# Smaller first groups, a float32 first tile and moved weight loads in a recommendation tower on 8 cores

**Trace summary.** How to read it: one execution, slowest core, us unless ns; L and a number is a source line. 1 busy time by engine, 2 the same in 40 slices (tenths; PEclk the granted TensorE clock), 3 DMA queues, 4 the chain that set the end, 5 groups by cost and what they waited for, 6 DMA issues and landing times.

```text
span 212.0 us, 2630 instructions; the slowest of 8 cores (200.6 to 212.0 us)
## 1 busy us (share of the span) xinstructions
PE 171.8 (81%) x703; PEld 129.7 (61%) x703; DVE 140.4 (66%) x359; ACT 131.2 (62%) x462; POOL 113.5 (54%) x94
## 2 busy tenths in 40 slices
PE   0773009759869999579999599999799999999776
PEld 0562007447647778357778377777477787777564
DVE  0220026468496867586877968859999779889941
ACT  2113000787692759826879847779697799999111
POOL 4777730025676876947887976424433436456000
PEclk9999555999996999969999969999999999999958
DMA  5659392470000029930157000570000000000000
GB/s 125 149 141 262 106 165 53 94 167 6 3 3 1 2 30 183 200 90 3 18 113 164 2 3 14 108 163 2 3 0 2 0 0 0 5 0 0 0 2 0
DMA packets 11549, 12.61 MB, mean 59 GB/s; under 512 B 2970, under 2 KB 9876, under 8 KB 11534
## 3 DMA queue, kind: packets, MB, share of 16 engines
q1 hardware_dynamic: 10126, 12.11, 25.5%
q0 software_dynamic: 1408, 0.34, 2.2%
HBM read 11.87 MB, written 0.57 MB: 59 GB/s over the span
## 4 chain that ended last, share of the span: by engine, by line
PE 38%; issue 28%; DVE 17%; DMA 7%; ACT 4%; SPq 3%; POOL 2%; POOLq 0%; DVEq 0%
PE x_bank L377 10%; DVE scaled L536 8%; PE y_bank L401 7%; PE y_bank L402 7%; PE y_bank L403 6%; DVE scaled L528 6%; DMA near<-circle 4%; PE y_bank L354 3%; DVE pairs L221 3%; DMA sel_raw<-in_sel 2%; POOL scaled L316 2%; ACT scaled L470 2%; PE y_bank L451 1%; SPq L285 1%; SPq L284 1%
## 5 line engine op out<-in xcount | busy, mean ns | idle before, releaser
L470 ACT ACTIVATE scaled<-y_bank,x 128x128 f32<-128x128 f32 x432 | 117.4, 427 | 34.7 <-PE y_bank L403 33.9
L316 POOL TENSOR_TENSOR scaled<-scaled 128x512 f32<-128x512 f32 x45 | 57.9, 1286 | 53.0 <-DVE x L569 18.7
L401 PE MATMUL y_bank<-w_high,x_low 128*128 128x512 f32 (+1 forms) x160 | 74.9, 468 | 1.5 <-DVE x_low L579 1.5
L304 POOL DMA_INDIRECT emb<-in_table,idx x44 | 55.1, 1253 | 26.5 <-PE y_bank L403 17.0
L528 DVE SCALAR_TENSOR_TENSOR scaled<-y_bank,x,scaled 128x128 f32<-128x128 f32 x192 | 53.8, 342 | 23.1 <-PE y_bank L403 19.5
L402 PE MATMUL y_bank<-w_low,x_high 128*128 128x512 f32 (+1 forms) x160 | 64.4, 402 | 0.0
L403 PE MATMUL y_bank<-w_high,x_high 128*128 128x512 f32 (+1 forms) x160 | 63.9, 399 | 0.0
L536 DVE TENSOR_TENSOR scaled<-scaled 128x768 f32<-128x768 f32 (+3 forms) x97 | 51.4, 530 | 6.6 <-POOL scaled L316 4.4
L377 PE MATMUL x_bank<-pairs,w_parts 117*128 117x384 f32 (+3 forms) x84 | 34.0, 503 | 26.3 <-issue 13.8
L401 PEld LDWEIGHTS y_bank<-w_high,x_low 128*128 128x128 f32 x160 | 31.0, 194 | 12.1 <-DVE x_low L579 2.1
L377 PEld LDWEIGHTS x_bank<-pairs,w_parts 117*128 117x128 f32 (+1 forms) x84 | 17.1, 214 | 33.5 <-issue 28.1
(11 more groups left out here) (48 smaller groups left out, 50.4 us busy)
## 6 DMA issues: line engine op xcount, KB each, us to landing
pairs<-circle SPq DMA_DIRECT2D x8, 409.5 KB
w_raw<-in_w SPq DMA_DIRECT2D x9, 256.0 KB
pairs<-circle SPq DMA_DIRECT2D x4, 351.0 KB
wt<-in_W_top SPq DMA_DIRECT2D x2, 512.0 KB
w_parts<-in_w SPq DMA_DIRECT2D x1, 819.0 KB
emb<-in_table,idx POOLq DMA_INDIRECT x44, 3.4
near<-circle SPq DMA_DIRECT2D x12, 58.5 KB
pairs<-circle SPq DMA_DIRECT2D x2, 273.0 KB
```

What stands on the lines that cost most here:

```text
L304: pool.indirect_dma_start(emb[:, n * D:(n + 1) * D], None, a["table"], bass.IndirectOffsetOnAxis(ap=idx[:, n:n + 1].bitcast(U32), axis=0)) ...
L316: pool.tensor_tensor(scaled[:, t % 2, 12:16, :], scaled[:, t % 2, 12:16, :], scaled[:, t % 2, 16 + 4 * n:20 + 4 * n, :], ALU.add).then_inc ...
L401: pe.matmul(dst, low, w2_high[:, cols], start=True, stop=False)
L470: ins = act.activation(scaled[:, t % 2, MB * n + k, :], y_bank[:, q % RING, k * S:(k + 1) * S], ACT.Copy, scale=x0[:, g % 2, u * M + m:u * ...
```

**Timings so far.**

| | before |
|---|---|
| median of 3 runs | 215.18 us (213.69 to 217.84) |
| profiled execution: time, span of the slowest core | 213.81 us, 212.0 us (core 3) |
| spans of the other seven cores | 200.6 to 204.9 us |
| busy on core 3: PE, DVE, ACT, POOL | 81%, 66%, 62%, 54% |
| a layer 1 matmul, 256 columns, in core 3's 31.55 to 37.77 us: 14 pieces | 6.22 us |
| core 3's last sum, from the end of the last multiply-adds to the maximum | 198.40 to 203.53 us |
| granted clock of core 3 in 14 to 31, 31 to 40 and 198 to 212 us | 0.69, 0.64, 0.76 |

**Computes.**

```python
e  = jnp.stack([tbl_f[ids[:, f]] for f in range(39)], axis=1)          # (1024, 39, 16)
x1 = relu(einsum('bhd,bmd,shm->bsd', e, e, W1) + b1)                   # S = 128 maps
x2 = relu(einsum('bhd,bmd,shm->bsd', x1, e, W2) + b2)
z  = concatenate([x1.sum(-1), x2.sum(-1), dense_ctx], axis=1)          # (1024, 272)
h  = relu(relu(z @ W_top1 + b_top1) @ W_top2 + b_top2)                 # 512, then 256
y  = h @ W_top3
```

**Patch.** The groups become 1, 1, 2, 3, 3, 3, 3 tiles. Tile 0 uses one float32 matmul per bank on the raw second-layer weights, so that the split is first needed in tile 1. The weights of layers 1 and 2 are loaded by ScalarE's queue, those of layer 2 in 5 loads of two banks rather than 10. The selection matrix is loaded as bytes. The dummy matmuls (19, 6 and 6) are gone. GpSimd issues 12 gathers ahead and the rest between the banks, and has one addition per tile instead of three in tiles 0 to 3. In the last tile VectorE adds its three banks into the same four blocks, GpSimd adds one bank, and the last sum has two 8-block steps and then 4, 2 and 1.

```diff
-FIRST_TILES = (2, 2)
-WARM_UP = (19, 6, 6)
+FIRST_TILES = (1, 1, 2)
...
-    GATHERS = {t: 3 for t in range(8)}
+    FIRST_GATHERS = 12
+    GATHERS = {(t, v): 2 if t < 4 and v < 2 else 1 for t in range(8) for v in range(3)}
+    def pool_adds(t):
+        return 1 if t < 4 else 3
...
-        sel_raw = sb("sel_raw", [JM, CH + 1, JM])
+        sel_raw = sb("sel_raw", [JM, CH + 1, JM], U8)
...
+        IN_FIRST = {"pe": {-1: {5: [0, 1], 6: [2, 3], 7: [4, 5], 8: ["x0", 6]}},
+                    "act": {-1: {5: ["maps"]}},
+                    "dve": {-1: {1: [0, 1, 2], 2: ["x0", "maps"]}}}
+        IN_ONE = {"pe": {-1: {3: [0], 4: [1], 5: [2], 6: [3], 7: [4, 5], 8: ["x0", 6]}},
+                  "act": {-1: {5: ["maps"]}},
+                  "dve": {-1: {0: [0], 1: [1, 2], 2: ["x0", "maps"]}}}
...
-                    "dve": {-3: {0: [0]}, -2: {0: [1], 2: [2]}, -1: {1: ["x0", "maps"]}}}
-        PLANS = {1: IN_TWO, 2: IN_LATE}
+                    "dve": {-4: {2: [0]}, -3: {2: [1]}, -2: {2: [2]}, -1: {1: ["x0", "maps"]}}}
+        PLANS = {1: IN_FIRST, 2: IN_ONE, 3: IN_TWO}
...
-            sp.wait_ge(gathered[0], 16 * gathers[0])
-            for q in range(8):
-                w2_load(q)
...
+            act.dma_start(w1_parts[:, :, :, :], a["w1"]).then_inc(w1_in, 16)
             act.wait_ge(sel_in, 16)
             act.activation(sel[:, :, :], sel_raw[:, :, :], ACT.Copy).then_inc(sel_rounded, 1)
+            act.wait_ge(gathered[0], 16 * gathers[0])
+            for n in range(NQ // 2):
+                cols = slice(2 * BANK * n, min(2 * BANK * (n + 1), M * S))
+                act.dma_start(w2_raw[:, cols], a["w2"][:, cols]).then_inc(w2_in[n], 16)
...
                 if t == 0:
+                    pe.wait_ge(w2_in[q // 2], 16)
+                if t == 1:
                     pe.wait_ge(w2_split, q + 1)
...
+                if t == 0:
+                    mm = pe.matmul(dst, x1_full[:, 0, 0:P], w2_raw[:, cols], start=True, stop=True)
+                else:
+                    pe.matmul(dst, low, w2_high[:, cols], start=True, stop=False)
+                    pe.matmul(dst, high, w2_low[:, cols], start=False, stop=False)
+                    mm = pe.matmul(dst, high, w2_high[:, cols], start=False, stop=True)
...
+            def fold_last(t):
+                dve.wait_ge(pool_added, pool_steps(t) + 1)
+                dve.wait_ge(dve_read, NV * (t + 1))
+                dve.wait_ge(act_scaled, NA * t + 5)
+                add_blocks(t, 0, 12, 8).then_inc(fold_step, 1)
+                dve.wait_ge(act_scaled, NA * (t + 1))
+                for n, (other, wide) in enumerate([(20, 8), (4, 4), (2, 2), (1, 1)]):
+                    dve.wait_ge(fold_step, fold_steps(t) + 1 + n)
+                    add_blocks(t, 0, other, wide).then_inc(fold_step, 1)
```

More of the change, by code:

```diff
@@ L22 @@
 U32 = mybir.dt.uint32
+U8 = mybir.dt.uint8
 ALU = mybir.AluOpType
@@ L76, in build, with pool_steps, fold_adds, fold_steps @@
     assert NQ == 2 * RING and S == P and BANK % used[0] == 0
-    GATHERS = {t: 3 for t in range(8)}
+    FIRST_GATHERS = 12
+    GATHERS = {(t, v): 2 if t < 4 and v < 2 else 1 for t in range(8) for v in range(3)}
+    def pool_adds(t):
+        return 1 if t < 4 else 3
+    def pool_steps(t):
+        return sum(pool_adds(n) for n in range(t))
+    def fold_adds(t):
+        return 7 if pool_adds(t) == 1 else 6
+    def fold_steps(t):
+        return sum(fold_adds(n) for n in range(t))
     def fields(q):
@@ L152, in build @@
         near_copied = sem("near_copied")
-        w2_in = [sem(f"w2_in{q}") for q in range(NQ)]
+        w2_in = [sem(f"w2_in{n}") for n in range(NQ // 2)]
         mask_in = sem("mask_in")
@@ L221, in form_pairs @@
             return engine.tensor_tensor(out, far, base, ALU.mult)
-        IN_TWO = {"pe": {-2: {4: [0], 6: [1], 8: [2]}, -1: {0: ["x0", 3], 1: [4], 2: [5], 3: [6]}},
-                  "act": {-1: {3: ["maps"]}},
[L228 to L232, removed]
+        IN_FIRST = {"pe": {-1: {5: [0, 1], 6: [2, 3], 7: [4, 5], 8: ["x0", 6]}},
[4 more added lines that the diff above has]
+                  "dve": {-1: {0: [0], 1: [1, 2], 2: ["x0", "maps"]}}}
+        IN_TWO = {"pe": {-2: {4: [0], 6: [1], 8: [2], 9: [3]}, -1: {0: ["x0"], 1: [4], 2: [5], 3: [6]}},
+                  "act": {-1: {3: ["maps"]}},
+                  "dve": {-2: {0: [0], 1: [1], 2: [2]}, -1: {1: ["x0", "maps"]}}}
+        IN_THREE = {"pe": {-3: {2: [0], 4: [1], 7: [2]}, -2: {2: [3], 4: [4], 7: [5]}, -1: {0: ["x0"], 2: [6]}},
                     "act": {-1: {3: ["maps"]}},
-                    "dve": {-3: {0: [0]}, -2: {0: [1], 2: [2]}, -1: {1: ["x0", "maps"]}}}
-        PLANS = {1: IN_TWO, 2: IN_LATE}
-        FOLDS = 6
+                    "dve": {-4: {2: [0]}, -3: {2: [1]}, -2: {2: [2]}, -1: {1: ["x0", "maps"]}}}
+        PLANS = {1: IN_FIRST, 2: IN_ONE, 3: IN_TWO}
         def planned(engine, t, place):
@@ L248, in _ @@
         def _(sp):
-            def w2_load(q):
-                sp.dma_start(w2_raw[:, w2_cols(q)], a["w2"][:, w2_cols(q)]).then_inc(w2_in[q], 16)
             sp.dma_start(idx_parts[:, :, :], a["idx"]).then_inc(idx_in, 16)
@@ L254, in _ @@
             sp.dma_start(row_mask[:, :], a["row_mask"]).then_inc(mask_in, 16)
-            sp.dma_start(w1_parts[:, :, :, :], a["w1"]).then_inc(w1_in, 16)
             sp.dma_start(ident[:, :], a["ident"]).then_inc(small_in, 16)
+            sp.dma_start(b1_col[:, :], a["b1"]).then_inc(small_in, 16)
             sp.dma_start(row_sum[:, :], a["row_sum"]).then_inc(small_in, 16)
-            sp.dma_start(b1_col[:, :], a["b1"]).then_inc(small_in, 16)
             for n in range(2):
                 sp.dma_start(scaled[:, n, AB, :], a["b2"].to_broadcast([P, S])).then_inc(small_in, 16)
-            sp.wait_ge(gathered[0], 16 * gathers[0])
-            for q in range(8):
-                w2_load(q)
             for g in range(1, NGR):
@@ L271, in _ @@
                     sp.dma_start(dst, src.unsqueeze(1).to_broadcast([M, 2, n])).then_inc(circle_out[g], 16)
-                if g == 1:
-                    for q in range(8, NQ):
-                        w2_load(q)
                 sp.wait_ge(circle_out[g], 16 * J)
@@ L314, in add_bank, with add_last @@
                 if n:
-                    pool.wait_ge(pool_added, 3 * t + n)
+                    pool.wait_ge(pool_added, pool_steps(t) + n)
                 pool.tensor_tensor(scaled[:, t % 2, 12:16, :], scaled[:, t % 2, 12:16, :],
                                    scaled[:, t % 2, 16 + 4 * n:20 + 4 * n, :], ALU.add).then_inc(pool_added, 1)
-            done = sum(gathers) - sum(GATHERS.values())
+            def add_last(t):
+                pool.wait_ge(folded, t)
+                pool.wait_ge(act_scaled, NA * t + 3)
+                pool.tensor_tensor(scaled[:, t % 2, 4:8, :], scaled[:, t % 2, 4:8, :],
+                                   scaled[:, t % 2, 8:12, :], ALU.add).then_inc(pool_added, 1)
+            done = FIRST_GATHERS
             gather(0, done)
@@ L324, in _ @@
                     pool.wait_ge(y_for_dve, NV * t + v + 1)
-                    if v < 2 and t:
-                        pool.wait_ge(fold_step, FOLDS * (t - 1) + 1 + v)
+                    if v < 2 and t and pool_adds(t - 1) == 3:
+                        pool.wait_ge(fold_step, fold_steps(t - 1) + 1 + v)
                         add_bank(t - 1, v + 1)
@@ L331, in _ @@
                         add_bank(t, 0)
-                    if v < GATHERS.get(t, 0):
-                        gather(done, done + 1)
-                        done += 1
+                    gather(done, done + GATHERS.get((t, v), 0))
+                    done += GATHERS.get((t, v), 0)
+            add_last(NT - 1)
             assert done == sum(gathers)
@@ L349, in turn_x0 @@
                 mm.then_inc(x0_turned, 1)
[L351 to L355, removed]
             def spread_x0():
@@ L385, in layer2 @@
                 if u == 0 and q == 0:
-                    pe.wait_ge(x1_split, g + 1)
+                    if g == 0:
+                        pe.wait_ge(x1_rounded, 1)
+                    else:
+                        pe.wait_ge(x1_split, g)
                 if t == 0:
+                    pe.wait_ge(w2_in[q // 2], 16)
+                if t == 1:
                     pe.wait_ge(w2_split, q + 1)
@@ L400, in layer2 @@
                 dst = y_bank[:, q % RING, 0:n]
-                pe.matmul(dst, low, w2_high[:, cols], start=True, stop=False)
-                pe.matmul(dst, high, w2_low[:, cols], start=False, stop=False)
-                mm = pe.matmul(dst, high, w2_high[:, cols], start=False, stop=True)
+                if t == 0:
+                    mm = pe.matmul(dst, x1_full[:, 0, 0:P], w2_raw[:, cols], start=True, stop=True)
+                else:
+                    pe.matmul(dst, low, w2_high[:, cols], start=True, stop=False)
+                    pe.matmul(dst, high, w2_low[:, cols], start=False, stop=False)
```

(74 more changed lines are left out.)

**Estimate beforehand.** TensorE was taken to bound the middle tiles, waits the first 45 us. A 6 to 8 us head gain put an ordinary core at about 196 us; half the stall kept the slowest span near 201, the time 203 us, range 194 to 212.

**Outcome.** The kernel now needs 8.9% more time.

The changed kernel took 231.56 us (median; 231.39 to 232.06) against 214.44 us for the kernel before on the same chip (211.55 to 217.84). In some executions the cores of a die, or single cores, take some per cent longer; comparisons go by the executions without this, and where an experiment had none, by its cores at the usual clock. So compared, the changed kernel took 1.0895 times as long, 95% interval 1.0797 to 1.0993: it is slower by some 19 us (231.6 against 212.6), where 12 us less were forecast.

A forecast was written before the change was run, and what follows sets the result against it.

The forecast's parts named there:

- the first 45 us: Opening stretch where the kernel waits; the change was said to act here and leave TensorE's work in the middle unchanged.
- just in time: Later groups' vectors through DRAM, as in the 9.4 us at 80 us; no gain was given there.
- The head: Work up to tile 2: earlier start, halved columns and earlier transfer, less tile 0's low clock; 6 to 8 us ahead.
- the start: Core 0's first pairs, free to begin at 17.0 us: three gathers instead of six bring them some 3.5 us forward.
- half the columns: Spread, pairs and layer 1 with one tile in group 0: 3 us less of 6.2 us.
- group 1's transfer: Shifted vectors through DRAM: start some 10 us earlier, half as large, so tile 0 no longer stands until 34.6 us.
- a low clock in tile 0: Float32 banks at half clock without dummies: about 1.7 us each for five or more, some 5 us more.
- the ordinary core: A core without the unexplained stall: 6 to 8 us ahead by tile 2, from 203 to about 196 us overall.
- The end: Shorter last sum saves about 1 us, taken back by a lower clock in the dense layers without the third dummies.
- The unexplained stand of one core: Core 3's 13.8 us loss at 17.7 us without a visible wait: about half remains, slowest span about 201 us.
- The strongest way to no gain: The stall returns whole on one core with weight loads issued earlier, and half-clock tile 0 eats the head start: 213 us.
- a late load of code: Early in the program: the stall as a fetch that queues behind weight loads, part of the 213 us no-gain case.

**Why the prediction was wrong.**

**The main cause.** The gathers were issued too late. The changed kernel issues 12 gathers ahead and the other 32 behind VectorE banks, where the kernel before issued 20 ahead. A group's pairs need its last gather, a write to DRAM and a shifted read, and that took about 16 us from the issue of the last gather and 13 to 14 from that of the write. Group 4's last gather now went out at 80.3 us of core 0, its copies were there at 96.0, and VectorE, in order, had come to them at 89.0. TensorE then waited 8.3 us, and with it the next gathers. Two experiments show it from both sides. With the gathers of before put back and nothing else, the time fell from 231.56 to 217.72 us, beside 214.11 us for the kernel before. With the new pace of the gathers put into the kernel before and nothing else, the time rose from 213.8 to 230.0 us.

**The second cause** is the plan, that is, the fixed places of the next group's work between the banks. From group 4 on it asks for the first two pieces of the pairs one VectorE bank sooner, and for layer 1 sooner on TensorE. With the plan put back alone, the cores at the usual clock took about 7 us less; with it put back on top of the gathers, the time fell from 217.72 to about 212 us, beside 213.8 for the kernel before. The two together hold the whole loss of 19 us.

**The step that failed.** The prediction said that the change acts on the first 45 us and leaves TensorE's work in the middle as it is, and that later groups still come through DRAM just in time, with no gain. It gave the middle no loss either, and slower by over 2% a chance of 0.05. Most of the loss came between 58 and 108 us of core 0, 5.7 us in tile 2 and 9.6 in tile 4. The sign was in the prediction's own row: 9.4 us, to 89.9 us, for such a copy on core 3 before, on which VectorE already stood for 2.2 us:

```profile
DVE pairs L221 <- DMA near<-circle: 2.2, 1, 2.2
```

"Just in time" thus meant on that core that nothing was left, and the diff both cut the gathers ahead from 20 to 12 and asked for the copies sooner. The new pace of the gathers had no term in the sum. A gather takes 1.0 us of GpSimd, which is off the path; as the start of a transfer it was on it.

**The head.** The forecast had the start 3.5 us sooner through three gathers less, 3 us won because spread, pairs and layer 1 of group 0 have half the columns, group 1's transfer some 10 us sooner, 5 us lost to a low clock in tile 0, and the ordinary core 6 to 8 us ahead by tile 2. On core 0, tile 2 began 4.9 us later (58.4 against 53.5 us). These terms were off.

- The start: the first step on the gathered vectors came at 13.4 us, as before. The weights of layer 1, now on ScalarE's queue at 0.74 us, ran beside the index load, and the index addition came at 7.3 us instead of 2.7. The Trainium skill (DMA: Bandwidth & Descriptors, Issuing engines are not separate DMA queues) says that transfers started by different engines run on the same 16 DMA engines and interleave. The trace agrees: with that one load put behind the indices, on their own queue, the addition came at 2.6 us. But this is not the whole: the first step then came at 15.2 and 15.3 us on the two cores at the usual clock, since the gathers' data landed late, and at 10.5 to 11.4 on the other six.
- Group 1's transfer: its first write went out at 21.2 us of core 0 instead of 23.4, some 2 us sooner and not 10. VectorE's wait for these copies, 6.5 us, did go.
- Tile 0: float32 banks at a mean granted clock of 0.82 with the whole of group 1's layer 1 among them made it 18.6 us long, against 19.1 with the wait. The forecast had 5 us for the low clock; the runs show some 3 (15.1 us on the one core at the full clock, 2.4 GHz, 18.1 in the middle).
- Tile 1: it now carries all seven pieces of the next group's layer 1, where it carried four, and took 14.5 us instead of 10.3. The forecast had no term for it.

Half the columns was a gain that did not come: layer 1 of group 0 took as long as before. On core 0 before, and then after:

```profile
18.45 3.19 PE L377 MATMUL x_bank<-pairs,w_parts 117*128 117x256 f32 x14
```

```profile
18.59 3.32 PE L386 MATMUL x_bank<-pairs,w_parts 117*128 117x128 f32 x14 [0.56 <-DVE pairs L238]
```

The 6.2 us from which the 3 us were taken are core 3's, at a mean granted clock of 0.52; the ordinary core took 3.2. With the dummies and the gathers of before put back, the half columns took 1.7 us on core 0, at 1.00, so that some 1.5 us were to be had. Taking the dummies out cost this gain, and the forecast had charged the low clock to tile 0's banks and to the dense layers alone.

With gathers and plan as before, what is left of the change took 211.94 and 212.43 us, against 212.26 to 214.41 for the kernel before. So the head gain of 6 to 8 us is not there even without the two causes above.

**The end** was right: 1 us saved by the shorter last sum, and as much lost to a lower clock in the dense layers. The last sum, from its first addition to the maximum, VectorE of core 0 before:

```profile
187.10 4.99 DVE L536 TENSOR_TENSOR scaled<-scaled 128x768 f32<-128x768 f32 x7
192.24 0.23 DVE L569 TENSOR_SCALAR x<-scaled 128x128 f32<-128x128 f32 x1
```

and after:

```profile
212.49 4.07 DVE L559 TENSOR_TENSOR scaled<-scaled 128x1024 f32<-128x1024 f32 x5 [0.29 <-POOL scaled L331]
216.59 0.23 DVE L604 TENSOR_SCALAR x<-scaled 128x128 f32<-128x128 f32 x1
```

It is 1.0 us shorter, from 187.10 to 192.24 against 212.49 to 216.59. From the maximum to the end of the span it is then 9.3 us instead of 8.4, at a mean granted clock of 0.65 instead of 0.73, which takes 0.9 us back, as forecast.

**The unexplained stand of one core** (core 3 lost 13.8 us before) was forecast to go by half. After, the slowest core lies 4.5 us above the middle of the eight, against 8.4 before, which is about half by luck: no VectorE stood like that in the profiled execution after. With the gathers put back the distance is 7.2 us. The strongest way to no gain that was named, a stand that comes back with tile 0 at a low clock, 213 us, named neither the cause nor the size.

**What to carry to other kernels.**

A cheap instruction that starts a transfer has a deadline: count back from the place where the in-order consumer asks for the data, over the whole chain (here gather, DRAM write, DRAM read: about 16 us), and compare it with the place of issue, not with the instruction's own time. Where issues are tied to the progress of the consumer, a late transfer delays the next issue, so that a miss can repeat at the next group (5.5 and then 7.0 us of VectorE here). When a change moves both the issue and the request, undo each alone and both together, and put the suspect alone into the kernel before. Price a step by a core in the same state: 6.2 us were taken from a core at half clock, where the ordinary core took 3.2.

**What the runs showed that was not expected.**

- GpSimd waited 2.2 us for the 40 KB of indices before, and 6.8 us when an 819 KB load was started 0.01 us earlier on another queue (core 0).
- Single cores stand up to 17 us early in the program with no wait that the profile names: VectorE for 16.7 us on core 3 before, for 13.3 us with the dummies back. The loads of the second-layer weights run in the same stretch. No packet of an instruction queue lies in core 3's stand (the first inside the span comes at 49.6 us, after it), so a late load of code, which the forecast had named, is not what the trace shows. What it is stays open; it wasn't tried.
- The dummies halved the time of group 0's layer 1 (1.7 us for 3.3 on core 0), but held the granted clock at 1.00 through tile 0 on one core of eight only. With them cores 5 and 7 took 217 to 225 us in every execution; one of these two was the longest of the kernel before on that chip in every execution too, so that the dummies are not shown to be the cause.
